# Additive layer run batch by batch, with the second batch's chain placed between the maxima of the next attention

### Which function is being tuned?

```python
def _L1_cond_ref(inputs, vector, attention_weights, temperature, values, operator, ff1, ...):
    att = inputs @ attention_weights
    att = att - jnp.max(att, axis=1, keepdims=True)
    att = jnp.exp(att * temperature)
    v = jnp.einsum('bsi,ihk->bshk', inputs, values)
    cumv = jnp.cumsum(v, axis=1)                       # 16 heads x 64
    denom = att * counts + EPS_ATT
    attn_out = att[..., None] * cumv / denom[..., None]
    op = attn_out.reshape(B, S, 1024) @ operator + vector[:, None, :]
    res = jax.nn.relu(jnp.concatenate([inputs, op], -1) @ ff1 + ff1_bias)
    res = res @ ff2 + ff2_bias + inputs
    return layernorm(res) * ln_gamma + ln_beta

def _L2_cond_ref(x, c, Wc, bc, Wq, bq, Wk, bk, Wv, bv, ...):
    xm = _modulate(_ln(x), sh_msa, sc_msa)
    q, k, v = ...                                      # 16 heads of 8 channels
    w = jax.nn.softmax(jnp.einsum('bqhc,bkhc->bhqk', q / DH, k), axis=-1)
    y = jnp.einsum('bhqk,bkhc->bqhc', w, v)
    ...
```

### Which lines change?

The value products of the additive layer are ordered by batch. Twelve of the 16 are made first, in two other PSUM banks; then batch 0 goes through all its operator products, its feed-forward, its norm and the adaptive norm, while the remaining value products and the first six operator products of batch 1 are put between these steps. The attention then begins for batch 0. The rest of batch 1 (two operator products, the feed-forward, both norms, the projections) is put between the maxima of groups 0 and 1, on all three engines; two new places in the ring of score banks hold its variance and its keys. Four runs of filler products ahead of and between the norms are gone, and there are fewer between the maxima. The first (causal) attention gets its value products in another split: the widest block in two halves, in slots 0 and 1, the next one in slot 2, the last two in slot 3. The diff, cut to its core (what is left out passes the new banks and counts on):

```diff
                         self.ring[-1:-1] = [("turn", i + 1)]
+                if not causal:
+                    self.ring.insert(3, ("norm", 0))
+                    self.ring.insert(7, ("keys", 0))
...
                     last = nc.tensor.matmul(ps[VW * j:VW * (j + 1), 7, T - self.width[k] + part * n:T - self.width[k] + (part + 1) * n],
                                             v_pad[:, i % 2, k, j, :],
                                             probs[:, i % 2, j, self.start[k] + part * n:self.start[k] + (part + 1) * n],
-                                            start=(k == 0), stop=(k == KT - 1 and part == parts - 1))
+                                            start=(k == 0 and part == 0), stop=(k == KT - 1 and part == parts - 1))
                 if k == KT - 1 and part == parts - 1:
                     last.then_inc(self.pv_done.sem, 1)
...
+            def pe_first_skewed(self, pe):
+                proj = self.proj
+                proj.pe_direct(pe)
+                for i in range(2):
+                    proj.pe_keys(pe, 0, i)
+                pe.wait_ge(val_ready, NB * NC)
+                proj.pe_values(pe, 0)
+                pe.wait_ge(const_pool, 3)
+                self.pe_max(pe, 0, 0)
+                operator_pe(pe, 1, 6)
+                self.pe_max(pe, 0, 1)
+                operator_pe(pe, 1, 7)
+                self.pe_max(pe, 0, 2)
+                first_half_pe(1)
+                self.pe_max(pe, 0, 3)
+                second_half_pe(pe, 1)
+                self.pe_max(pe, 0, 4)
+                spare_products(pe, 4, 7)
+                self.pe_max(pe, 0, 5)
+                residual_pe(pe, 1)
+                self.pe_max(pe, 0, 6)
+                norm1.centre(pe, 1, stream1)
+                self.pe_max(pe, 0, 7)
+                norm1.variance(pe, 1)
+                self.pe_max(pe, 1, 0)
+                spare_products(pe, 3, 7)
+                self.pe_turn(pe, 0)
+                self.pe_max(pe, 1, 1)
+                spare_products(pe, 3, 7)
+                self.pe_max(pe, 1, 2)
+                self.pe_scores(pe, 0, 0)
+                pe.wait_ge(ln_out, norm1.count(1))
+                norm2a.centre(pe, 1)
+                self.pe_max(pe, 1, 3)
+                self.pe_scores(pe, 0, 1)
+                self.pe_max(pe, 1, 4)
+                self.wait_bank(pe, "norm", 0)
+                norm2a.variance(pe, 1)
+                self.pe_scores(pe, 0, 2)
+                self.pe_max(pe, 1, 5)
+                self.pe_scores(pe, 0, 3)
+                self.pe_max(pe, 1, 6)
+                self.pe_scores(pe, 0, 4)
+                self.wait_bank(pe, "keys", 0)
+                for i in range(2):
+                    proj.pe_keys(pe, 1, i)
+                self.pe_max(pe, 1, 7)
+                proj.pe_values(pe, 1)
+                self.pe_scores(pe, 0, 5)
+                self.pe_max(pe, 2, 0)
+                self.pe_scores(pe, 0, 6)
+                self.pe_max(pe, 2, 1)
+                self.pe_turn(pe, 1)
+                self.pe_scores(pe, 0, 7)
+                pe.wait_ge(*proj.v_ready.at(NB))
...
+                    value = (((0, 2, 0),), ((0, 2, 1),), ((1,),), ((2,), (3,)), (), ())
                     for s in range(self.slots):
                         maxima(1)
                         self.pe_scores(pe, i, s)
-                        if s < KT:
-                            self.pe_values(pe, i - 1, s)
+                        for part in value[s]:
+                            self.pe_values(pe, i - 1, *part)
...
+            def dve_skewed(self, dve):
+                proj = self.proj
+                proj.dve_direct(dve)
+                proj.dve(dve, 0)
+                for n in range(6):
+                    self.dve_max(dve, 0, n)
+                residual_dve(dve, 1)
+                for n in range(6, 8):
+                    self.dve_max(dve, 0, n)
+                for n in range(2):
+                    self.dve_max(dve, 1, n)
+                norm1.apply(dve, 1)
+                for n in range(2, 6):
+                    self.dve_max(dve, 1, n)
+                norm2a.apply(dve, 1)
+                for n in range(6, 8):
+                    self.dve_max(dve, 1, n)
+                proj.dve(dve, 1)
+                self.dve_rest(dve)
...
+            def act_first_skewed(self, act):
+                operator_act(act, 1)
+                relu_act(act, 1)
+                norm1.square(act, 1)
+                norm1.rstd(act, 1)
+                self.act_turn(act, 0)
+                self.act_exp(act, 0, 0)
+                norm2a.square(act, 1)
+                self.act_exp(act, 0, 1)
+                norm2a.rstd(act, 1)
+                for s in range(2, 5):
+                    self.act_exp(act, 0, s)
+                self.proj.act(act, 1)
+                for s in range(5, 7):
+                    self.act_exp(act, 0, s)
+                self.act_turn(act, 1)
+                self.act_exp(act, 0, 7)
...
         opT = big[:, 1, 2, :].rearrange("p (b t) -> p b t", t=T)
         resT = big[:, 1, 3, :].rearrange("p (b t) -> p b t", t=T)
+        def value_bank1(n):
+            return 6 if n >= 12 else 6 + n % 2
+        def value_pe(pe, n):
+            b, c = n // NC, n % NC
+            if c == 0:
+                pe.wait_ge(cum_ready, b + 1)
+            if n >= 2:
+                pe.wait_ge(val_ready, n - 1 if n <= 12 else n)
+            nc.tensor.matmul(ps[:, value_bank1(n), :], w_val1[:, c * P:(c + 1) * P], cum[:, b, :], start=True,
+                             stop=True).then_inc(val_ps, 1)
...
+        def operator_pe(pe, b, c):
+            pe.wait_ge(scaled, NC * b + c + 1)
+            if c + 2 < NC:
+                repeat_pe(b, c + 2)
+            last = nc.tensor.matmul(ps[:, 4 * b + 3, :], w_op1[:, c, :], scaled1[:, b, c % 2, :],
+                                    start=(c == 0), stop=(c == NC - 1))
+            last.then_inc(op_ps if c == NC - 1 else op_step, 1)
...
                 pe.wait_ge(mlp0.stream, b + 1)
                 nc.tensor.matmul(ps[VW * b:VW * (b + 1), 1, :], w_att1[:, :], xT[:, b, :], start=True, stop=True).then_inc(att_ps, 1)
-            for n in range(NB * NC):
-                c, b = n // NB, n % NB
-                if c == 0:
-                    pe.wait_ge(cum_ready, b + 1)
-                else:
-                    pe.wait_ge(val_ready, n - 1)
-                nc.tensor.matmul(ps[:, 4 * b, :], w_val1[:, c * P:(c + 1) * P], cum[:, b, :], start=True,
-                                 stop=True).then_inc(val_ps, 1)
-            pe.wait_ge(val_ready, NB * NC)
+            for n in range(12):
+                value_pe(pe, n)
+            pe.wait_ge(ratio, RATIO_STEPS - 3)
+            for c in range(2):
+                repeat_pe(0, c)
+            for c in range(NC):
+                if c == NC - 1:
+                    first_half_pe(0)
+                operator_pe(pe, 0, c)
+            value_pe(pe, 12)
+            second_half_pe(pe, 0)
+            value_pe(pe, 13)
+            residual_pe(pe, 0)
+            value_pe(pe, 14)
+            norm1.centre(pe, 0, stream1)
             pe.wait_ge(ratio, RATIO_STEPS)
-            for n in range(2):
-                repeat_pe(n)
-            for n in range(NB * NC):
-                pe.wait_ge(scaled, n + 1)
-                if n + 2 < NB * NC:
-                    repeat_pe(n + 2)
-                else:
-                    b = n % NB
-                    nc.tensor.matmul(ps[:, 4 * b, :], w_ff1[:, 0, :], xT[:, b, :], start=True, stop=False)
-                c, b = n // NB, n % NB
-                last = nc.tensor.matmul(ps[:, 4 * b + 3, :], w_op1[:, c, :], scaled1[:, b, c % 2, :],
-                                        start=(c == 0), stop=(c == NC - 1))
-                last.then_inc(op_ps if c == NC - 1 else op_step, 1)
-            for b in range(NB):
-                pe.wait_ge(op_ready, b + 1)
-                nc.tensor.matmul(ps[:, 4 * b, :], w_ff1[:, 1, :], opT[:, b, :], start=False, stop=True).then_inc(ff1_ps, 1)
-            for b in range(NB):
-                pe.wait_ge(ff1_ready, b + 1)
-                nc.tensor.matmul(ps[:, 4 * b + 1, :], w_ff2[:, :], resT[:, b, :], start=True, stop=True).then_inc(ff2_ps, 1)
-        def repeat_pe(n):
-            c, b = n // NB, n % NB
-            nc.tensor.matmul(ps[:, 4 * b + 1, :], pair_sel[:, c, :, :].rearrange("p a b -> p (a b)"), r_parts[:, b, :],
-                             start=True, stop=True).then_inc(rep_ps, 1)
+            for c in range(2):
+                repeat_pe(1, c)
+            norm1.variance(pe, 0)
+            for c in range(2):
+                operator_pe(pe, 1, c)
+            value_pe(pe, 15)
+            pe.wait_ge(ln_out, norm1.count(0))
+            norm2a.centre(pe, 0)
+            operator_pe(pe, 1, 2)
+            norm2a.variance(pe, 0)
+            for c in range(3, 6):
+                operator_pe(pe, 1, c)
...
             act.wait_ge(att_bias, 2)
```

(183 more changed lines are left out.)

2 lines of the change are left out of this document (removed).

### What does the profiler show before the change?

One profiled execution on the slowest core, in us unless ns is written; L12 is line 12 of the kernel. 1 busy time (PEld: TensorE's weight loads), 2 busy tenths in 40 slices (PEclk: granted clock), 3 DMA queues, 4 the chain that ended last, 5 costly groups with the idle time before them and its releaser, 6 DMA issues.

```text
span 545.5 us, 8588 instructions
## 1 busy us (share of the span) xinstructions
PE 509.2 (93%) x3401; PEld 190.0 (35%) x3402; DVE 348.2 (64%) x567; ACT 330.1 (61%) x438; POOL 178.8 (33%) x180
## 2 busy tenths in 40 slices
PE   6998898999899999999999978999999999999996
PEld 4543333243343332222223333334333343333333
DVE  5788887218542898999803167877777777872121
ACT  3446778563305437888883656676776667675153
POOL 5014545320000000000111215667657775677120
PEclk9899999999999999999999989999999999999999
DMA  6341640000000231001000000000000000000001
GB/s 192 91 117 40 181 128 2 1 0 0 0 1 0 75 100 38 11 18 28 1 1 16 1 0 16 16 1 16 1 16 16 2 14 2 1 1 0 1 0 38
DMA packets 20825, 16.11 MB, mean 30 GB/s; under 512 B 2305, under 2 KB 19890, under 8 KB 20786
## 3 DMA queue, kind: packets, MB, share of 16 engines
q1 hardware_dynamic: 19298, 13.87, 9.2%
q10 hardware_dynamic: 1488, 1.70, 1.0%
HBM read 10.85 MB, written 4.72 MB: 29 GB/s over the span
## 4 chain that ended last, share of the span: by engine, by line
PE 75%; DVE 16%; ACT 5%; issue 2%; DMA 1%; SPq 0%; POOL 0%; another core or an unknown queue 0%; DVEq 0%; ACTq 0%
PE ps L1478 11%; DVE neg_max L974 10%; PE ps L1459 8%; PE ps L843 6%; PE ps L792 4%; PE ps L1385 4%; PE ps L570 4%; PE ps L1426 3%; PE ps L481 3%; PE ps L826 3%; PE ps L1553 3%; PE ps L565 3%; PE ps L1212 3%; PE ps L1467 3%; PE ps L1197 2%
## 5 line engine op out<-in xcount | busy, mean ns | idle before, releaser
L974 DVE TENSOR_REDUCE neg_max<-ps 128x1 bf16<-128x512 f32 (+3 forms) x256 | 134.5, 586 | 14.2 <-PE ps L792 5.8
L1008 ACT ACTIVATE big<-ps 128x1024 f32<-128x1024 f32 (+1 forms) x112 | 106.1, 967 | 28.5 <-PE ps L826 28.3
L1651 DVE TENSOR_REDUCE neg_max<-ps 128x2 bf16<-128x1024 f32 x64 | 78.5, 1229 | 26.7 <-PE ps L1426 26.7
L1583 ACT ACTIVATE big<-ps 128x1024 f32<-128x1024 f32 x64 | 63.7, 1021 | 24.6 <-PE ps L1467 24.3
L1691 POOL TENSOR_TENSOR hid<-hid,big 128x1024 f32<-128x1024 f32 x32 | 75.4, 2356 | 6.3 <-ACT big L1583 1.6
L1478 PE MATMUL ps<-big,w_ada 128*64 128x512 f32 x256 | 64.9, 606 | 0.0
L1691 POOL TENSOR_TENSOR hid<-big 128x1024 f32<-128x1024 f32 x16 | 41.9, 2620 | 60.9 <-ACT big L1583 60.9
L843 PE MATMUL ps<-big,v_pad 128*32 128x256 f32 (+3 forms) x656 | 61.1, 448 | 0.4
L1055 POOL COPY v_pad<-v_all 128x128 f32<-128x128 f32 x16 | 4.6, 292 | 162.7 <-PE ps L843 85.2
L792 PE MATMUL ps<-k_pad,q_st 64*128 64x512 f16 (+3 forms) x256 | 43.3, 344 | 10.2 <-DVE neg_max L974 7.8
L826 PE MATMUL ps<-q_exp,k_pad 64*128 64x512 f16 (+3 forms) x256 | 41.3, 339 | 1.4 <-ACT q_exp L998 0.8
(11 more groups left out here) (227 smaller groups left out, 817.2 us busy)
## 6 DMA issues: line engine op xcount, KB each, us to landing
k_pad<-stacked SPq DMA_DIRECT2D x56, 32.0 KB, 1.8
w_pair<-in_L_cond_W_qkv SPq DMA_DIRECT2D x8, 192.0 KB, 2.7
stacked<-hid SPq DMA_DIRECT2D x8, 128.0 KB, 2.4
stacked<-q_hi SPq DMA_DIRECT2D x8, 128.0 KB, 2.3
stacked<-k_hi SPq DMA_DIRECT2D x8, 128.0 KB, 2.4
q_st<-stacked SPq DMA_DIRECT2D x2, 384.0 KB, 3.4
w_up<-in_L_cond_W SPq DMA_DIRECT2D x3, 256.0 KB, 2.9
w_down<-in_L_cond_W SPq DMA_DIRECT2D x3, 256.0 KB, 3.2
```

What stands on the lines that cost most here:

```text
L974: nc.vector.tensor_reduce(neg_max[:, i % 2, t, at:at + 1], ps[:, self.max_bank(m, h), self.max_place(ts, t)], AX_X, ALU.max, negate=True). ...
L1008: nc.scalar.activation(probs[:, i % 2, e:GH:2, at:at + n], ps[:, bank:bank + 2, 0:n], ACT.Exp, scale=self.scale).then_inc(self.exp_done.se ...
L1583: nc.scalar.activation(probs3[:, u % 2, :, k, :], ps[:, bank:bank + 2, :], ACT.Exp, scale=DW ** -0.5).then_inc(exp3_done, 1)
L1651: nc.vector.tensor_reduce(neg_max3[:, u % 2, t, :, 0], ps[:, bank:bank + 2, :], AX_X, ALU.max, negate=True).then_inc(max3_taken, 1)
```

### How long did it take before?

| what | us |
|---|---|
| median of 3 runs | 547.47 |
| lowest, highest | 547.18, 547.61 |
| profiled execution: its own time | 547.2 |
| profiled execution: span on the core | 545.5 |
| busy in the span: TensorE, VectorE, ScalarE, GpSimd | 509.2, 348.2, 330.1, 178.8 |
| granted clock of TensorE, mean (1 is full speed) | 0.993 |

### What did the forecast say?

VectorE's maxima were taken as the limit once the second attention starts them. From 547.5 us, 9 us (13 earlier, less work and stalls given back) and 0.5 us for the causal split were subtracted: 538.0 us, range 535.0 to 541.8.

### Faster or slower?

The kernel now needs 1.5% less time.

The changed kernel takes 539.29 us (median of 4 runs, 537.61 to 540.76) beside 547.42 us for the kernel before in the same session: ratio 0.9849, 95% interval 0.9829 to 0.9869, so 8.1 us faster. The profiled execution took 539.64 us, its span is 537.9 us.

The account below looks back on a forecast made before the run.

Parts of the forecast that it names:

- What sets the end: Second attention: VectorE is the limit from the first maxima on, so the end follows their start plus work put between them.
- The earlier start: Additive layer to second attention: first maximum at about 171 us instead of 184.4, 13 us earlier.
- The price per fp32 product: TensorE products ahead of and between the maxima: a 128x512 product in fp32 costs about 0.9 us.
- What was given back: Between the second attention's maxima: 3.2 us of VectorE work plus 1 us of stalls, leaving 9 us of the 13.
- 3.2 us of work on VectorE: Between the maxima: batch 1's residual sum (0.75 us) and two norm applications (0.69 + 0.55 us each).
- 1 us of stalls: Groups 0 and 1 of the second attention: batch 1's keys wait for score banks, put at 1 us.
- The causal attention: First attention: halving the largest value-product block (0.99 us) frees a few tenths in some six groups, counted as 0.5 us.
- The strongest way to slower: Batch 1's chain holds TensorE's in-order queue, starving maxima 1 us in each of 16 steps: 550 us; slower had chance 0.03.

### Why was the prediction right, and where its terms were off?

**The main cause.** The kernel is 8.1 us faster because the maxima of the second attention, on which VectorE is the limit from there on (48.5 of 53.2 us busy in the kernel before), start 12.60 us sooner after the additive layer begins (44.83 us instead of 57.43), while the work put between them and its waits give 3.7 to 5.2 us back. The maxima start sooner because the second batch's last products, feed-forward, norms and projections no longer stand ahead of them. That was shown by undoing it: with the additive layer ordered by batch, but the second batch finished before the attention, the kernel took 551.37 us beside 547.75 for the original one, and the first maximum came 61.72 us after the layer began. Filler products that this run adds account for at most 2.6 us of that, an estimate from their rows in the chain of waits. The other part of the change, the split in the causal attention, isn't needed for the gain: without it the changed kernel took 539.77 us beside 547.03.

**What sets the end.** The forecast took VectorE's maxima as the limit behind their start, so that a shift of the steady groups (from the seventh reduction of their third group on, where the maxima follow one another without a gap) would reach the end in full. It did: from there to the end of the span it is 332.84 us before and 332.73 us after. Both profiles hold one stretch in which TensorE's granted clock reads 0.50 in this part (324 to 326 us before, 316 to 318 after); in five profiles of other kernels of this case, without such a stretch there, the part takes 331.30 to 331.31 us.

**The earlier start.** Thirteen us were forecast, 12.60 measured. TensorE has 10.8 us less to do in that stretch (54.51 to 43.67 us busy; 2.9 us of this are filler products, behind which TensorE waited before as well) and 1.8 us less idle time. The price per fp32 product, about 0.9 us, held: a product stands in the trace as two records, which take 0.86 us in the chain. The Trainium skill, page "FP8 and Floating Point Precision", section "TensorE Precision Notes", gives four passes for a true FP32 product; the times in the trace agree, with 0.86 us for a 128x512 product in fp32 and 0.22 us for an fp16 one (1.29 us for six filler products).

**What was given back.** The prediction counted 3.2 us of work on VectorE and 1 us of stalls, taken as 4 us in its sum. Where TensorE's clock stayed at full speed the stretch from the first maximum to the steady groups grew by 3.73 us, from 28.31 to 32.04: VectorE's busy time by 2.7 us (25.49 to 28.16) and its idle time by 1.1 us (2.82 to 3.88). Both terms were right to within half a us. They are not independent, though, so that each came out close is in part luck: cutting the second batch's three pieces of work on VectorE to 16 columns, 2.05 us less work, shortened the stretch by only 1.20 us, to 30.84, and the wait ahead of the maxima behind the second batch's keys grew from 1.36 to 2.13 us. There the key products wait for score banks that ScalarE's exponentials free (TensorE stands still for 0.52 us until an exponential ends).

**The term that was missed.** In the first profile the stretch took 33.48 us. Ahead of the key products TensorE worked 5.87 of 9.00 us; then its granted clock read 0.50 (196 to 198 us), which is the 1.2 GHz of its two levels, and the four records of the two key products took 3.19 us instead of 1.98. The cost was 1.44 us (33.48 - 32.04). In a second profile of the same kernel, and in one without the causal split, TensorE worked 5.88 us in the same 9.00 and the clock did not fall. The Trainium skill, page "TensorE: Matmul & The Clock Gate", section "Part 1: The HAM clock gate (the "warmup" mystery)", says that the number of matmuls at the low level at the start of a kernel varies from run to run of the same kernel; of a fall in the middle of a kernel that sentence does not speak, but here too the executions differ, with 3.19 and 1.98 us for the same products. Filler products ahead of them went with a full clock and 32.05 us, no better than the undisturbed stretch without them, so what would hold the clock up remains open.

**The causal attention.** Half a us was forecast from cutting its largest block of value products in two. The period of a group fell from 7.83 to 7.60 us, but the keys of group 5 (counted from 0), loaded by DMA, land no earlier, so what the groups ahead gain is waited away: VectorE's wait for them was 0.20 us without the new split and 0.86 and 1.88 us with it, in two profiles of the changed kernel. None of the six profiles with the split begins the second running sum before 126.75 us; the two without it have 126.92 and 126.72. So no profile shows the half us. By the medians the question stays open. Without the split the changed kernel took 539.77 us, with it 539.39, each with a spread of over 6 us. On the original kernel the split alone measured 545.98 beside 547.75 us (ratio interval 0.9935 to 0.9998); in the two profiles 1.5 us of this lie behind the second attention, where the original's clock reads 0.50 at 324 to 326 us and the other's does not, but among the executions with a mean granted clock of 0.995 or 0.996 the medians still differ by 1.5 us (545.65 and 547.18).

**The sum.** 538.0 us were forecast, in a range of 535.0 to 541.8; 539.29 and, in another session, 539.39 us were measured. In the profiles the gain was 7.6 us where the prediction had 9.5: 0.4 us less from the earlier start, 1.2 us more given back (5.17 instead of 4, of which 1.44 is the stretch at half clock), and nothing seen from the causal attention instead of 0.5; the other two stretches of the span gave 0.2 us. Where the clock stayed at full speed the earlier start and what was given back leave 8.87 us (12.60 - 3.73), beside the 9 us forecast. The strongest way to slower, in which the second batch's chain starves the maxima by 1 us in each of 16 steps, did not come about: VectorE's idle time in the stretch grew by 1.1 us in all, 2.5 us at half clock.

### What carries over to other kernels?

When an engine limits a stage, ask what the other half of the data does ahead of that stage's first step, and move the half that isn't needed yet between the steps of the limiting engine: its serial waits then cost little, and what is paid is part of its own work on that engine plus the waits at a few shared banks. Price it by two spans of the trace, start of the layer to first step and first step to steady state, and undo the move alone to see that it is the cause. Before speeding up a stage that is fed by DMA, look for the load that lands just in time: it becomes the wait.

### What did the hardware show that was not expected?

The load of one group's keys (group 5, counted from 0) became the chain in the causal attention: from the last of its issues to landing it took 3.66 us in one profile of the changed kernel and 4.67 in another, while weight loads ran on the same queue, and VectorE waited 0.86 and 1.88 us. Over the six profiles of kernels with the split the load took 2.54 to 5.44 us and the wait 0.86 to 2.98. The granted clock of TensorE fell to 0.50 in a stretch in which the engine never stood still for more than 0.9 us at a time, and at other places of the span in other executions: at 316 to 318 us in both profiles of the changed kernel, not in the one without the split. That the spread of the changed kernel's runs (537.61 to 540.76 us, against 547.18 to 547.61 for the original in the same session) comes from these two is possible by their size, but no run isolates it; with more executions the original spreads as well, from 546.13 to 554.28 us.
